# The weighted sum of an attention step issued behind all four scores and the remaining maximum units of the step, in a transformer block on eight cores

**Profiler page.** One profiled execution on the slowest core, in us unless ns is written; L12 is line 12 of the kernel. 1 busy time (PEld: TensorE's weight loads), 2 busy tenths in 40 slices (PEclk: granted clock), 3 DMA queues, 4 the chain that ended last, 5 costly groups with the idle time before them and its releaser, 6 DMA issues. The chain is left out here.

```text
span 629.1 us, 8447 instructions; the slowest of 8 cores (619.1 to 629.1 us)
## 1 busy us (share of the span) xinstructions
PE 483.5 (77%) x2642; PEld 319.5 (51%) x2642; DVE 427.1 (68%) x1028; ACT 219.8 (35%) x499; POOL 273.5 (43%) x408
## 2 busy tenths in 40 slices
PE   1567778887887779997891236999999988679985
PEld 1457677777785445664450112544444324456653
DVE  0478998988766489898474242888677731588961
ACT  2433245234113211223353003556656783212111
POOL 3268788777564175688552030000010021375542
PEclk9756687678768689999796576999999997889998
DMA  8910000000000300000039995000000000000000
GB/s 249 225 33 1 1 1 1 1 1 1 2 1 1 68 0 1 1 1 1 1 100 132 169 139 62 3 2 3 1 1 2 2 2 0 2 1 17 18 17 18
DMA packets 15756, 20.08 MB, mean 32 GB/s; under 512 B 1312, under 2 KB 14496, under 8 KB 15648
## 3 DMA queue, kind: packets, MB, share of 16 engines
q1 hardware_dynamic: 14800, 16.39, 11.7%
q0 software_dynamic: 912, 3.15, 3.6%
HBM read 15.27 MB, written 4.19 MB: 31 GB/s over the span
## 5 line engine op out<-in xcount | busy, mean ns | idle before, releaser
L1872 DVE TENSOR_REDUCE att_maxes<-att_MX 128x1 f32<-128x512 f32 (+3 forms) x192 | 94.1, 549 | 51.3 <-PE att_MX L2012 44.6
L1985 ACT ACTIVATE att_PT<-att_ST 128x512 f32<-128x512 f32 (+3 forms) x192 | 83.7, 493 | 54.4 <-PE att_ST L2045 43.2
L2009 PE MATMUL att_MX<-att_KT,att_QT 128*128 128x512 bf16 (+3 forms) x192 | 62.4, 345 | 23.9 <-DMA att_KT<-att_spread 19.4
L2042 PE MATMUL att_ST<-att_QT,att_KT 128*128 128x512 bf16 (+3 forms) x192 | 62.1, 336 | 16.5 <-DMA att_QT<-att_max_rows 13.9
L1454 PE MATMUL gla_score_ps<-gla_qq,gla_kk 128*128 128x64 f32 x224 | 51.1, 359 | 10.8 <-POOL gla_ks L1180 7.6
L1948 POOL TENSOR_TENSOR x_all<-x_all,att_w_bo 128x256 f32<-128x256 f32 x8 | 5.8, 724 | 117.7 <-DVE x_all L1907 117.5
L1454 PEld LDWEIGHTS gla_score_ps<-gla_qq,gla_kk 128*128 128x128 f32 x224 | 48.7, 268 | 15.1 <-issue 9.0
L661 PE MATMUL ffn_shared_ps<-wdT,ffn_hqT 128*128 128x256 f32 x192 | 51.1, 411 | 1.9 <-ACT ffn_hqT L536 1.9
L661 PEld LDWEIGHTS ffn_shared_ps<-wdT,ffn_hqT 128*128 128x128 f32 x192 | 37.2, 204 | 18.5 <-issue 9.2
L559 PE MATMUL ffn_gate_ps<-wgT,ffn_xqT 128*128 128x352 f32 x128 | 45.3, 501 | 0.9 <-ACT ffn_xqT L542 0.9
L2009 PEld LDWEIGHTS att_MX<-att_KT,att_QT 128*128 128x128 bf16 x192 | 19.1, 100 | 52.3 <-DMA att_KT<-att_spread 19.8
(11 more groups left out here) (222 smaller groups left out, 1161.9 us busy)
## 6 DMA issues: line engine op xcount, KB each, us to landing
att_spread<-att_part SPq DMA_DIRECT2D x2, 1536.0 KB, 13.1
att_KT<-att_spread SPq DMA_DIRECT2D x6, 256.0 KB, 18.2
att_KT<-att_spread POOLq DMA_DIRECT2D x6, 256.0 KB, 17.8
x_all<-x SPq DMA_DIRECT2D x1, 1024.0 KB, 6.5
att_KT<-const_fills SPq DMA_DIRECT2D x1, 1024.0 KB, 11.9
att_QT<-const_fills SPq DMA_DIRECT2D x1, 1024.0 KB, 7.6
out<-x_all SPq DMA_DIRECT2D x8, 128.0 KB, 1.7
att_QT<-att_spread SPq DMA_DIRECT2D x1, 768.0 KB, 9.6
```

The lines of the kernel that those rows point to most:

```text
L1872: VE.tensor_reduce(maxes[:, ph, hh, i % HALF_TILES, half:half + 1], MX[:, u % UNIT_RING, 0:unit_keys(i, half)[0]], AX.X, ALU.max).then_inc ...
L1985: A(PT[:, m % 2, hh, cs:QHALF], ST[:, (GROUP * m + hh) % SCORE_RING, cs:QHALF], ACT.Exp, scale=SCALE_B).then_inc(done["exp"], 1)
L2009: last = mm(MX[:, u % UNIT_RING, 0:keys], QT[:, PHASES[ph][0], h, at:at + P], KT[:, h, k_first:k_first + keys], start=True, stop=not masked)
L2042: last = mm(ST[:, n % SCORE_RING, cs:QHALF], KT[:, h, kt * P:(kt + 1) * P], QT[:, qh, h, cs:QHALF], start=True, stop=not diag)
```

**Starting point.**

| what | before |
|---|---|
| time, median of 3 runs | 633.29 us (632.17 to 634.33) |
| the profiled execution: span of the slowest core (core 3) | 629.1 us |
| spans of the eight cores in it | 619.1 to 629.1 us |
| TensorE busy / VectorE busy / ScalarE busy | 483.5 (77%) / 427.1 (68%) / 219.8 us (35%) |
| first and last start of a weighted-sum matmul | 388.5 and 524.2 us |
| 410 to 430 us: TensorE, VectorE, ScalarE busy | 18.36, 17.65, 11.43 us of 20 |
| 470 to 490 us: the same | 19.28, 15.70, 13.34 us of 20 |

**Reference program.**

```python
    x = x + _L0_attn_a_ref(_layernorm(x, axis=-1), ...)
    x = x + _L0_ffn_ref(_layernorm(x, axis=-1), L0_ffn_w_gate, L0_ffn_w_up, L0_ffn_w_down)
    x = x + _L0_attn_b_ref(_layernorm(x, axis=-1), ...)
    x = x + _L0_ffn_ref(_layernorm(x, axis=-1), L0_ffn_w_gate, L0_ffn_w_up, L0_ffn_w_down)

    def _L0_attn_b_ref(qkv, Wq, bq, Wk, bk, Wv, bv, Wo, bo):
        ...
        scores = jnp.einsum('bqhd,bkhd->bhqk', q, k) * SCALE
        causal = jnp.triu(jnp.ones((S, S), dtype=bool), k=1)
        scores = jnp.where(causal[None, None], -1e+30, scores)
        attn = jax.nn.softmax(scores, axis=-1)
        out = jnp.einsum('bhqk,bkhd->bqhd', attn, v).reshape(B, S, D)
        return out @ Wo.T + bo
```

**Modification.** In the loop over the steps, the weighted sum of step m and, at a phase's first step, the turning of the phase before are issued behind the fourth score of step m+1 and all remaining maximum units of the step. Before, they stood behind the third score, ahead of the fourth score and of the units from the fourth on. VectorE's, ScalarE's and GpSimd's programs are the same.

```diff
                 if m - 1 in OUT_STEPS:
                     project_output(OUT_STEPS.index(m - 1))
-                weigh(m)
-                if s == 0 and ph > 0:
-                    turn_half(ph - 1)
                 for hh in range(SCORE_RING, GROUP):
                     next_unit()
                     if m + 1 < len(STEPS):
                         scores(m + 1, hh)
                 while units:
                     next_unit()
+                weigh(m)
+                if s == 0 and ph > 0:
+                    turn_half(ph - 1)
```

**Forecast.** TensorE and VectorE were taken to alternate as the bound in the attention steps. A gain of 4.8 us less 1.6 us at phase starts gave net 3.2 of 633.3 us, so 630.1 us, range 625.5 to 636.0.

**Effect.** The kernel now needs 1.3% more time.

| what | before | after |
|---|---|---|
| time, median of 4 runs each | 633.81 us (632.17 to 635.94) | 645.96 us (639.8 to 649.64) |
| ratio of the undisturbed runs | 1 | 1.0132 (95% interval 1.0085 to 1.018) |
| span of the slowest core, profiled execution | 629.1 us (core 3) | 638.0 us (core 5) |
| spans of the eight cores | 619.1 to 629.1 us | 627.1 to 638.0 us |
| ScalarE's first to last copy of a finished phase (L1959) | 126.7 us | 134.3 us |

The kernel became slower by 1.3%, about 8.4 us. The median of all four runs lies higher than the ratio says, because it includes disturbed runs that the ratio leaves out.

The account below looks back on a forecast made before the run.

Parts of the forecast that it names:

- the fourth score's exchange with the sum: In steps with three units or fewer, the exponential the fourth score waits for has begun by then; counted as nothing.
- The phase starts: At seven phase starts the last phase's copy, turning and division come 0.22 us later, VectorE waits that much longer: 1.6 us.
- The way to slower that was named: At seven phase starts ScalarE's copy, third exponential, next scores wait, 0.6 us each: 4.2 us, 637.5 us; slower by over 0.3%: 0.21.
- The gain: In 24 steps with more than three units, about half of VectorE's 0.39 us idle returns, 0.2 us each, 4.8 us.
- VectorE's idle time of 0.39 us: Between third and fourth unit VectorE empties the ring and idles during the weighted sum; about half expected back.

**Why the prediction was wrong.**

**The terms.** The attention runs in 48 steps, one for each tile of keys, in 8 phases. In a step TensorE computes four groups of scores of the next step into three PSUM banks, so the fourth can only start when ScalarE has taken the exponential that frees its bank. It also computes the step's weighted sum and up to eight maximum units, score tiles that VectorE reduces. In 16 "copy steps" ScalarE has a small copy besides its exponentials: at the seven phase starts that of the finished phase's result, in the others that of maxima or an output tile that TensorE has turned (one phase start has such a second copy for maxima, one for an output tile). The length of a step is the time from its first score matmul to the next step's; sums are over steps 1 to 45. To restore a step is to put its sum back ahead of the fourth score and of the fourth unit.

**The outcome and its cause.** The kernel became 1.3% slower (ratio 1.0132, 1.0085 to 1.018), where 630.1 us, 0.5% faster, had been forecast. The main cause: the weighted sum, about 1 us of TensorE's work whose inputs are ready by then, had stood exactly where TensorE has to wait for ScalarE, and the change took it away from there. TensorE's direct waits for exponentials rose from 2.1 to 9.7 us. Where a small copy of ScalarE stands ahead of the exponential that frees a score bank, the fourth score cannot start sooner in either order: 1.35 us behind TensorE's turning of an output tile before and 1.34 us after. Before, the sum ran in that time; after, TensorE stood for 0.96 us and did the sum later. The cause was shown by halving the change: the sum moved behind the fourth score alone made the kernel 1.9% slower (1.0191, 1.0116 to 1.0266), the sum moved behind the units alone left it nearly as it was (1.0013, 0.9985 to 1.0041; 1.2 us by the steps).

**The step that failed.** The prediction said of the fourth score's exchange with the sum that "the exponential that it waits for has begun by then, so I count nothing". That holds in plain steps, whose lengths are the same to 0.01 us in many cases (steps 17, 25 to 28, 34, 35, 42, 43). It fails in steps in which ScalarE copies turned maxima or a turned output tile behind its four exponentials: the copy waits for TensorE's turning, and the exponential for the copy. I had read ScalarE's program for the phase starts alone. The nine copy steps that are no phase starts became 3.84 us longer in sum, though their units pull the other way: five of them (13, 18, 20, 29, 37) lost 4.2 us, three lost 0.1 us or less, and step 22, with six units, became 0.48 us shorter. With all 16 copy steps restored, the nine were 1.15 us shorter than before. The Trainium skill says on its page "PSUM — Partial Sum Buffer" (section "Engine vs sequencer instructions") that the queues of ScalarE, VectorE and GpSimd are strict FIFO; the trace agrees, as the first exponential of step 19, whose score TensorE had computed from 446.22 us on, starts at 448.06 us behind a copy that itself started at 447.77 us.

**The phase starts.** They were priced at 0.22 us each, 1.6 us, the start distance of one score, for the copy, the turning and the division that come later; they cost 7.28 us. Two things were missed. The copy of the finished phase waits for the sum of the phase's last step, and TensorE soon needs the exponential behind that copy; VectorE's wait for the turned result rose with it from 19.7 to 26.8 us (28.4 us on the slowest core). And the fourth score of the phase start itself lost its cover. With the last step of each of the seven phases ahead restored, 4.3 us of the 7.28 came back, and ScalarE's wait ahead of the copy fell from 8.9 to 2.2 us. The rest comes mainly from the two phase starts that are copy steps too, 1.59 and 1.14 us. Restoring the seven first steps instead brought back 3.7 us. The two shares, 8.0 us together, are more than the loss, so they overlap and do not add.

**The way to slower that was named** was this chain at the phase starts, from ScalarE's copy over the third exponential to the next scores, at 0.6 us for each, 4.2 us, for a time of 637.5 us; to be slower at all had a chance of 0.21. The mechanism was right (with the last step of each phase restored, four of the five phase starts without a second copy lost nothing), and so was, roughly, the size at these five (0.47 to 0.89 us each, 3.4 us); the two with one cost 2.13 and 1.76 us, which makes the 7.28 us, and the nine other copy steps it did not name at all. The time of about 642 us that the ratio gives lies above the range's upper end of 636.0 us.

**The gain.** 0.2 us in each of 24 steps with more than three units, 4.8 us, had been forecast. The count was wrong: 21 steps have more than three, which would have made 4.2 us. Only 13 of them are neither phase starts nor copy steps, and without step 0, whose length the cores do not repeat, 12. These became 2.1 us shorter in sum, 0.05 to 0.55 us each where anything was won. VectorE's idle time of 0.39 us behind the weighted sum in step 30 was gone, as forecast, but over the attention its waits for units stayed about the same (from 390 us on, 15.0 to 17.1 us before and 15.4 to 16.6 us after, on the cores with complete records). One of the 12, step 9, was 0.60 us longer: VectorE's division at the phase start ahead came late, and TensorE stood for 0.52 us in step 9 until VectorE had emptied a bank of the units' ring. The excess fell to 0.22 us when that phase start was restored. Of the copy steps, step 7, with eight units, came out nearly even (+0.07 us); restored, it was 0.30 us shorter than before, so it lost by the change as well. In step 21 nothing was lost (0.00 us) because TensorE has other matmuls between the turning and the fourth score, the projection of an output tile, 0.97 us from start to start, in either order.

**The check of the whole account.** With the sum in its old place in the copy steps and in each phase's last step, and in the new place in the other 26 steps, the phase starts were as long as before (+0.01 us), steps 1 to 45 together 1.54 us shorter, and the kernel was faster: ratio 0.9934 (0.9881 to 0.9987). With the copy steps alone restored the ratio was 0.9995 (0.9959 to 1.0031); the late copy at the phase starts, 3.00 us, ate what the rest had won.

**What to carry to other kernels.**

An independent block of work on the bounding engine has a second use: it covers the latency of a round trip to another engine. Before moving it, list for every wait behind it what stands ahead of the awaited result in the other engine's program, step kind by step kind, the rare steps too: here 22 of 48 steps turned a gain of 2.3 us into a loss of 8.2 us, from the first score of step 1 to ScalarE's last copy. A change of order that pays in most steps can be made conditional on the step at no cost when the program is unrolled.

**What the runs showed that had not been expected.**

The lengths of steps 1 to 45 repeated to about 0.01 us on the cores, while the whole times of one kernel spread by 0.5% and more. With an order changed in some steps only, the time from step 1 to the last copy settled differences of 0.2 to 2.3 us (+1.24, -0.15, -2.31 us) that the ratios, with intervals of 0.3 to 0.5% (2 to 3 us) to either side, could hardly separate. Where such a sum begins matters: step 0 differed by up to 1.4 us between the cores of one kernel, since the granted clock rose from 0.50 to 1.00 somewhere inside it, and would have covered differences of this size. A direct wait can also be shorter than its cost: at step 18 the profile puts 0.96 us down to the exponential, and the step became 1.05 us longer.
